# Self-attentions with two heads in the row halves and projections in one run, and a symmetric product of the context

### Which function is being tuned?

```python
# layer 0, cross-attention without a softmax over keys: so K^T V is computed through ctx^T ctx
Q = Sq @ Wq_w.T + Wq_b;  K = Sk @ Wq_w.T + Wq_b;  V = Sv @ Wq_w.T + Wq_b    # Sk = Sv = ctx, 16 heads of 64
qk = einsum('bqd,bkd->bqk', Q1, K1) / sqrt(d)
X1 = softmax(einsum('bqk,bkd->bqd', qk, V1), axis=-1)
...
# layer 1, two self-attentions of 16 heads of 16 over 256 tokens ("attn" with rotary positions, "ffn" without)
q, k, v = x @ Wq + bq, x @ Wk + bk, x @ Wv + bv
scores = einsum('bhqd,bhkd->bhqk', q, k) * hd ** -0.5
out = einsum('bhqk,bhkd->bhqd', softmax(scores), v) @ Wo + bo
```

### What does the change do?

The context product computes only the upper part of high x high (257 and 129 columns instead of twice 257), one low x high product into two banks of its own instead of two mixed ones, and then adds this product and its transpose by matmuls with the identity (`add_low`); the missing lower block comes from a transpose (`mirror`). Three buffers hold the parts instead of two, and ScalarE makes all four high parts of the next image before the exponentials.

The self-attentions hold two heads of a pair in rows 0 to 50 and 64 to 114 of a stack (three parts of 16 rows instead of four; the low x low part is left out), so the stacks are half as long. All eight projections and the values come first. One unit of the first pass is 1024 scores and one maximum instruction; two `pair` buffers serve as a ring for units, transposed maxima and transposed outputs. Maxima are turned per batch of 16 heads; 18 units stand before the second pass and 14 beside its first steps. Exponentials take 512 columns in three banks. Rows of ones come by DMA from memory instead of GpSimd memsets. The zero fill of `x_slots` reads a quarter-wide source.

```diff
-                            pe.matmul(bank[m][:, 0:D + 1], hi[:, j, mc], hi[:, j, :], start=(c == 0 and j == 0), stop=False)
-                            pe.matmul(bank[m][:, 0:D], hi[:, j, mc], lo[:, j, :], start=False, stop=False)
-                            last = pe.matmul(bank[m][:, 0:D + 1], lo[:, j, mc], hi[:, j, :], start=False,
+                            pe.matmul(bank[m][:, m * P:D + 1], hi[:, j, mc], hi[:, j, m * P:D + 1],
+                                      start=(c == 0 and j == 0), stop=False)
+                            last = pe.matmul(bank[2 + m][:, 0:D + 1], lo[:, j, mc], hi[:, j, :], start=(c == 0 and j == 0),
                                              stop=(c == NCB - 1 and j == CB - 1))
                     last.then_inc(s_gram_blk, 1)
...
+            def add_low(b):
+                pe.wait_ge(s_grame, 4 * b + 2)
+                for m in range(KT):
+                    pe.matmul(bank[m][:, m * P:D + 1], ident[:, :], low_high[:, m, m * P:D + 1], start=False, stop=False)
+                    for i in range(m, KT):
+                        last = pe.matmul(bank[m][:, i * P:(i + 1) * P], low_high[:, i, m * P:(m + 1) * P], ident[:, :],
+                                         start=False, stop=(i == KT - 1))
+                last.then_inc(s_gsym, 1)
+            def mirror(b):
+                pe.wait_ge(s_grame, 4 * b + 3)
+                pe.transpose(bank[1][:, 0:P], gram[:, 0, P:2 * P], ident[:, :]).then_inc(s_gsym, 1)
...
@@ SyncE, self_io
                 for half in range(2):
+                    bs = slice(2 * half, 2 * half + 2)
+                    for i in range(4):
+                        n, m = divmod(i, KT)
+                        sa.wait(sp, "flo", 4 * half + i + 1)
+                        for part, src in enumerate((sa.hi, sa.lo)):
+                            sp.dma_start(scr[n, part, bs, m * P:(m + 1) * P, :].rearrange("b p q -> p b q"),
+                                         src[:, half, m, n * 512:(n + 1) * 512].rearrange("p (b q) -> p b q", b=2))\
+                                .then_inc(signals["fst"].s, 16)
+                    sa.wait(sp, "fst", 128 * (half + 1))
                     for n in range(2):
-                        order, dst = (((0, 1, 0, 1), sa.q), ((0, 0, 1, 1), sa.k))[n]
+                        order, dst = (((0, 1, 0), sa.q), ((0, 0, 1), sa.k))[n]
                         for r, part in enumerate(order):
-                            for b in (2 * half, 2 * half + 1):
-                                sp.dma_start(dst[16 * r:16 * r + 16, b * H:(b + 1) * H, :],
-                                             scr[n, part].rearrange("(h d) (b q) -> b d h q", d=HD, b=B)[b])\
+                            for e in range(2):
+                                src = scr[n, part, bs].rearrange("b (h e d) q -> e d (b h) q", e=2, d=HD)[e]
+                                at = HALF * e + HD * r
+                                sp.dma_start(dst[at:at + HD, 2 * PAIRS_B * half:2 * PAIRS_B * (half + 1), :], src)\
                                     .then_inc(signals[f"qk{half}_loaded"].s, 16)
...
@@ TensorE, self_attention
+                def first_pass(b, i):
+                    g4, qt = divmod(i, 2)
+                    if i == 0 and b % 2 == 0:
+                        sa.wait(pe, f"qk{b // 2}_loaded", 16 * SELF_LOADS)
+                    to = ring_pair()
+                    for p in range(2):
+                        at = PAIRS_B * b + 2 * g4 + p
+                        for e in range(2):
+                            rws = head_rows(e, R_MAX)
+                            last = pe.matmul(to[:, e * 512 + p * S:e * 512 + (p + 1) * S], sa.q[rws, at, qt * P:(qt + 1) * P],
+                                             sa.k[rws, at, :], start=True, stop=True)
+                    last.then_inc(signals["ring"].s, 1)
...
                 for job in range(len(SELF_JOBS)):
                     project(job)
-                    if job == 5:
-                        values(range(0, 4))
-                    for i in ITEMS_AFTER.get(job, ()):
-                        first_pass(i)
-                turn_maxima(0)
-                values(range(4, T))
+                values(range(0, T))
                 sa.wait(pe, "flo", len(SELF_JOBS))
+                for b in range(2):
+                    for i in range(SELF_UNITS):
+                        first_pass(b, i)
+                        if b == 1 and i == SELF_EARLY - 1:
+                            turn_maxima(0)
+                for i in range(SELF_EARLY):
+                    first_pass(2, i)
+                turn_maxima(1)
...
+                for n in range(SELF_STEPS):
                     g, c = divmod(n, 2)
+                    if n % (SELF_STEPS // B) == 0:
+                        sa.wait(pe, "mrow", SELF_ROWS * (n // (SELF_STEPS // B) + 1))
                     if n >= 2:
-                        sa.wait(pe, "exp", n - 1)
-                    for h in range(GH):
-                        last = pe.matmul(pair[n % 2][:, h * S:(h + 1) * S], sa.k[:, g * GH + h, c * P:(c + 1) * P],
-                                         sa.q[:, g * GH + h, :], start=True, stop=True)
-                    last.then_inc(signals["s2"].s, 1)
-                    if n == SELF_MAX_STEP:
-                        turn_maxima(1)
-                    for i in items_beside(n):
-                        first_pass(i)
+                        sa.wait(pe, "exp", 2 * n - 2)
+                    scores(n, 0, 0)
+                    if n >= 1:
+                        sa.wait(pe, "exp", 2 * n - 1)
+                    scores(n, 1, 0)
+                    scores(n, 0, 1).then_inc(signals["s2"].s, 1)
+                    scores(n, 1, 1).then_inc(signals["s2"].s, 1)
+                    if n in SELF_TURN_STEP:
+                        turn_maxima(SELF_TURN_STEP[n])
+                    if unit_beside(n):
+                        b, i = unit_beside(n)
+                        first_pass(2 + b, i)
                     if n >= 1:
                         weigh(n - 1)
                     if c == 1 and g >= 1:
                         turn_out(g - 1)
...
@@ ScalarE
             for b in range(B):
                 if b + 1 < B:
-                    ctx_block_high(NCB * (b + 1))
-                    ctx_block_high(NCB * (b + 1) + 1)
+                    for c in range(NCB):
+                        ctx_block_high(NCB * (b + 1) + c)
...
-                for n in range(2 * NG):
+                for n in range(2 * SELF_STEPS):
                     sa.wait(act, "s2", n + 1)
-                    if n >= NP_:
-                        sa.wait(act, "pv", n - NP_ + 1)
-                    act.activation(pexp[n % NP_][:, :, :].rearrange("p h q -> p (h q)"), pair[n % 2][:, :], ACT.Exp,
-                                   scale=SCALE).then_inc(signals["exp"].s, 1)
+                    if n >= NUE and n % 2 == 0:
+                        sa.wait(act, "pv", (n - NUE) // 2 + 1)
+                    act.activation(unit_exp[n % NUE], bank[SCORE_BANKS[n % 3]], ACT.Exp, scale=SCALE)\
+                        .then_inc(signals["exp"].s, 1)
...
@@ SyncE, zero fill of the slots
-            sp.dma_start(x_slots.rearrange("(c p) n -> p c n", p=P),
-                         zeros[:, :].rearrange("p (o n) -> p o n", o=1).to_broadcast([P, SLOTS // P, D])).then_inc(s_xz, 16)
+            sp.dma_start(x_slots.rearrange("(p c) (a n) -> p (c a) n", p=P, a=4),
+                         zeros[:, :].rearrange("p (o n) -> p o n", o=1).to_broadcast([P, SLOTS // P * 4, D // 4]))\
+                .then_inc(s_xz, 16)
```

More of the change, by code:

```diff
@@ L91, in build @@
         mask_scr = dram("mask_scr", [NG, S2], F16)
+        ones_scr = dram("ones_scr", [1, 2 * S2], F16)
         x_slots = dram("x_slots", [SLOTS, D], F32)
         y_slots = dram("y_slots", [SLOTS, D], F32)
-        self_scr = [dram(f"self_scr{i}", [2, 2, D, NTOK], F16) for i in range(2)]
+        self_scr = [dram(f"self_scr{i}", [2, 2, B, D, S], F16) for i in range(2)]
         x = sb("x", [P, T, D])
@@ L115, in build @@
         esum = sb("esum", [P, T])
-        zeros = sb("zeros", [P, D])
+        zeros = sb("zeros", [P, D // 4])
+        ones = sb("ones", [P, 2 * S2 // P], F16)
         gate_t = sb("gate_t", [P, T, ER + ES])
@@ L321, in build @@
             ctx_sb = [sb(f"ctx_sb{i}", [P, CB, D], F32, sc) for i in range(NBUF)]
-            ctx_hi = [sb(f"ctx_hi{i}", [P, CB, D + 1], F16, sc) for i in range(2)]
-            ctx_lo = [sb(f"ctx_lo{i}", [P, CB, D], F16, sc) for i in range(2)]
+            ctx_hi = [sb(f"ctx_hi{i}", [P, CB, D + 1], F16, sc) for i in range(NPART)]
+            ctx_lo = [sb(f"ctx_lo{i}", [P, CB, D], F16, sc) for i in range(NPART)]
             q0T = sb("q0T", [P, W0 // P, NTOK], F32, sc)
@@ L539, in __init__, with unit_beside @@
                 self.s, self.each = sem("self_" + name), each
-        SELF_LOADS = 16
+        SELF_LOADS = 12
```

(162 more changed lines are left out.)

131 lines of the change are left out of this document (67 added, 64 removed).

### What did one profiled run look like?

The page is one execution under the profiler, slowest core; times in us unless marked ns, Lnnn a source line. Parts: engine busy times, 40 slices in busy tenths (PEclk is TensorE's granted clock), DMA queues, the critical chain, the costliest instruction groups (busy, mean ns, idle before and its releaser), DMA issues.

```text
span 2139.8 us, 35084 instructions
## 1 busy us (share of the span) xinstructions
PE 1764.3 (82%) x14036; PEld 970.6 (45%) x14036; DVE 1357.8 (63%) x2183; ACT 1063.1 (50%) x1834; POOL 329.7 (15%) x255
## 2 busy tenths in 40 slices
PE   7998857888779999946999999999995588757876
PEld 5566645555447888611333333333342244523442
DVE  2231353252066999769999999999926654236556
ACT  3311112666653777212999999999970044112510
POOL 3213131676503000320000000000002000200000
PEclk9998979999978999956999999999997698968968
DMA  7123010777625566255253443523002611063100
GB/s 292 47 72 133 1 38 20 224 222 234 210 98 178 197 205 211 70 100 90 55 87 75 76 86 64 98 55 75 23 1 35 78 13 40 20 83 36 41 0 20
DMA packets 134879, 198.14 MB, mean 93 GB/s; under 512 B 20886, under 2 KB 100136, under 8 KB 130476
## 3 DMA queue, kind: packets, MB, share of 16 engines
q1 hardware_dynamic: 133052, 191.56, 35.6%
q0 software_dynamic: 1664, 4.33, 0.7%
HBM read 144.55 MB, written 50.99 MB: 91 GB/s over the span
## 4 chain that ended last, share of the span: by engine, by line
DVE 41%; PE 37%; SPq 9%; DMA 5%; issue 4%; ACT 2%; POOL 2%; DVEq 0%; ACTq 0%; POOLq 0%
DVE mx_part L2088 25%; SPq L741 6%; PE pair L1471 3%; DVE w_lo L1909 2%; PE pair L1163 2%; PE bank L1130 2%; DVE mx L2178 2%; PE bank L986 2%; DMA xT<-x_slots 2%; PE bank L1266 2%; PE bank L248 2%; PE bank L1375 2%; DVE hid_lo L1990 2%; PE bank L1030 1%; PE pair L1325 1%
## 5 line engine op out<-in xcount | busy, mean ns | idle before, releaser
L1640 ACT ACTIVATE pexp_all<-bank 128x512 f32<-128x512 f32 x1024 | 551.9, 595 | 94.3 <-PE bank L1280 81.0
L2088 DVE TENSOR_REDUCE mx_part<-pair 128x2 f32<-128x1024 f32 x512 | 583.0, 1213 | 13.0 <-PE pair L1252 10.8
L1266 PE MATMUL bank<-pexp_all,vst 128*17 128x256 f32 x4096 | 321.6, 386 | 6.0 <-issue 6.0
L1252 PE MATMUL pair<-kst,qs 49*128 49x512 f16 x1024 | 210.0, 407 | 40.8 <-DVE mx_part L2088 28.0
L1280 PE MATMUL bank<-qs,kst 52*128 52x256 f16 x2048 | 203.3, 271 | 0.0
L1252 PEld LDWEIGHTS pair<-kst,qs 49*128 49x128 f16 x1024 | 50.4, 93 | 269.6 <-DVE mx_part L2088 215.0
L1280 PEld LDWEIGHTS bank<-qs,kst 52*128 52x128 f16 x2048 | 120.6, 95 | 57.0 <-ACT pexp_all L1640 18.4
L1650 ACT ACTIVATE pexp_all<-pair 128x1024 f32<-128x1024 f32 x64 | 65.5, 1024 | 151.4 <-PE pair L1395 149.9
L1266 PEld LDWEIGHTS bank<-pexp_all,vst 128*17 128x17 f32 x4096 | 68.6, 95 | 114.7 <-issue 105.0
L1163 PE MATMUL pair<-w_hi,hid_hi 128*128 128x256 f16 x368 | 101.1, 275 | 2.1 <-DVE w_lo L1909 2.1
L2178 DVE TENSOR_REDUCE mx<-bank 128x2 f32<-128x512 f32 x128 | 82.2, 685 | 31.6 <-PE bank L1347 29.5
(11 more groups left out here) (311 smaller groups left out, 3306.8 us busy)
## 6 DMA issues: line engine op xcount, KB each, us to landing
w_f<-in_w_all SPq DMA_DIRECT2D x34, 1024.0 KB, 5.7
kst<-k_scr SPq DMA_DIRECT2D x192, 128.0 KB
v_scr<-v_st SPq DMA_DIRECT2D x64, 272.0 KB, 2.6
vst<-v_scr SPq DMA_DIRECT2D x16, 1088.0 KB, 5.8
ctx_sb<-in_ctx SPq DMA_DIRECT2D x16, 1024.0 KB, 4.9
cT<-in_ctxT SPq DMA_DIRECT2D x32, 512.0 KB, 4.4
k_scr<-k_hi SPq DMA_DIRECT2D x128, 64.0 KB, 2.5
k_scr<-k_lo SPq DMA_DIRECT2D x128, 64.0 KB, 2.3
```

The lines of the kernel that those rows point to most:

```text
L1252: last = pe.matmul(pair[n % 2][:, e * 512:(e + 1) * 512], qs[g % NBK][rws, p, qt * P:(qt + 1) * P], kst[g % NBK][rws, p, kb * 512:(kb + 1) ...
L1266: last = pe.matmul(bank[3][32 * h:32 * h + HV, 0:S], vst[g % 2][:, c, h * HV:(h + 1) * HV], unit_exp[n % NUE][:, p * S:(p + 1) * S], start ...
L1640: act.activation(unit_exp[n % NUE], bank[SCORE_BANKS[n % 3]], ACT.Exp, scale=SCALE).then_inc(s_exp, 1)
L2088: dve.tensor_reduce(mx_part[:, :, 2 * p + qt, kb], pair[n % 2][:, :].rearrange("p (e k) -> p e k", e=2), X_AXIS, ALU.max).then_inc(s_mx, 1)
```

### How long did it take before?

| What | us |
|---|---|
| median of 3 runs (2142.32 to 2149.18) | 2144.0 |
| profiled execution; its span | 2141.58; 2139.8 |
| TensorE matmul busy; VectorE; ScalarE; GpSimd | 1764.3; 1357.8; 1063.1; 329.7 |
| first self-attention in the chain of waits: projections from; first maxima scores from; second pass from | 1633.96; 1674.52; 1720.87 |
| second self-attention: the same | 1881.97; 1917.34; 1956.00 |
| mean granted TensorE clock of the span | 0.902 |

### What happened to the run time?

The kernel now needs 5.5% less time.

The kernel after takes 2022.47 us (median of 8 runs, 2017.98 to 2029.8), the one before 2140.75 us (median of 8, 2134.59 to 2149.18): a ratio of 0.9449, 95% interval 0.9428 to 0.9469, or 118 us less. That is outside the predicted range of 2025 to 2085 us and 26 us more gain than the 92 us that were forecast. The profiled execution took 2025.1 us with a span of 2023.4 us; matmul, VectorE, ScalarE and GpSimd busy times are 1702.2, 1341.6, 1063.6 and 285.6 us, and the mean granted clock of the span is 0.913.

The account below looks back on a forecast made before the run. Bounds: TensorE's six full-width context products, then self-attention engines waiting for late stacks, small maxima and an open store. Savings of 25, 37 and 34 us sum to 96, less 4 for clock and queued stacks: 2052 us, range 2025 to 2085.

Parts of the forecast that it names:

- the sentence that the constant rows stand off the path: Constant rows and the larger zero fill: claimed to stand off the path, with no saving counted for them.
- the 4 us taken off for a lower clock and queued stacks: Whole kernel: 4 us subtracted from the 96 us sum of savings, for a lower clock and queued stacks.
- 37 and 34 us: Self-attentions: first saves 37 us, ending near 1741 instead of 1779.1; second some 34, from earlier loads, same units and steps.
- 14 steps at 1.7, 18 at 1.1, waits 3: First self-attention's second pass: fourteen steps beside a unit 1.7 us each, eighteen bare ones 1.1, waits 3, ending near 1741.
- the start of the maxima: First self-attention: values end near 1668, twelve loads land near 1670, then eighteen units at 1.21 us end near 1692.
- 28.8 us for the eight projections: First self-attention: eight projections at 3.6 us each, after which the values end near 1668.
- the open store: Self-attentions before the change: a 6 us store of maxima stands open before the second pass; forecast to be gone.
- its 25 us: Context product: 7 us saved for each of three images and 4 for the first, 25 us in all.
- where 4 were forecast: Context product, first image: 4 us saved, its pace being set by GpSimd.
- where 7 were forecast each time: Context product, three images: 7 us saved each, after copies, completing products and mirror give 3 us back.
- The rival named in the prediction: Self-attentions: back-to-back stores and loads queue, stacks 25 us later in each; with slower steps about 2155 us; no separate chance.
- The rival's other half: Self-attentions: ring shared by maxima, transposes and outputs serialises VectorE and TensorE, 1.5 us more in 64 steps; no separate chance.

### Why the prediction missed the size: two kinds of work were called off the path, and one was on it

**The main cause of the outcome.** The change saves 118 us: 2022.5 against 2140.8 us. Some 66 us come from the two self-attentions (33.9 and 31.9 us between their projections and their outputs), 33 to 35 us from GpSimd fills that it no longer makes, and some 21 us from the context product. With the fills alone put back, waited for by nobody, the kernel took 2055.1 us, 32.6 us more; with only the full context product put back it took 2043.2 us, 20.8 us more. The share of the self-attentions is read from the two profiles and fits what the two runs leave of the 118 us (65 us); they were not undone alone. The clock is not behind it: the granted clock in the two was 0.84 and 0.81 before and 0.85 and 0.81 after.

**The step that failed** is the sentence that the constant rows stand off the path. The change takes the rows of ones from memory by DMA instead of filling them on GpSimd, and as no engine waited for the fills, their price was put at nothing. But in the kernel before, a fill of 64 x 8192 f32 (6.92 us) starts as soon as the residual is complete, together with the normalisation, and the VectorE `tensor_scalar` on 8 columns that follows did not finish before the fill did: 5.95 us for `var_eps` and 6.00 us for `rtmp`, against 0.17 us each without fills. Ahead of the layer 1 cross-attention four fills of 3.5 to 3.7 us did the same to `var_eps` (2.15 us), `rtmp` (2.96 us) and to the eight tile operations (9.92 us, against 2.67 us for eight without fills). From the statistics on, the three places took 16.5, 28.6 and 20.6 us before, and 4.8, 17.0 and 9.0 us after: 34.8 us, which alone is more than the 26 us by which the forecast was off. The other terms went the other way or little: the self-attentions won 5 us less than forecast, the product some 4 us less, and the 4 us taken off for a lower clock and queued stacks were not lost (the granted clock of the span rose from 0.902 to 0.913). The hold-ups were visible: an 8-column operation of 6 us stands in the chain of waits of the kernel before.

**What kind of hold-up it is.** With each fill cut into eight, the same two operations took 0.48 and 0.83 us, and eight tile operations behind them 8.06 us instead of 2.67; the kernel took 2042.2 us. So what counts here is the length of one GpSimd instruction and how many VectorE operations of this kind meet one, not the bytes filled. The hold-up also picks its operations: between the two of 6 us, while the second fill ran, a reciprocal took 0.20 us and two `tensor_tensor` 0.17 us each. The Trainium skill, in "SBUF — State Buffer", section "Who interferes with whom", says that VectorE and GpSimd share one pair of ports as an exclusive lock held for a whole instruction, that `tensor_scalar` can take that pair, and that a `tensor_tensor` with both inputs in SBUF contends only with a GpSimd instruction that reads. This case's trace agrees in all three points: with 6.00 us for a `tensor_scalar` that ended within 0.05 us of the fill, and with 0.17 us for a `tensor_tensor` beside a fill, which only writes. This would have been the way to see the 35 us ahead of time.

**The self-attentions came out nearly as forecast.** Forecast were 37 and 34 us, measured 33.9 and 31.9. The order of the terms held: in the first one, first scores to second pass went from 46.4 us (1674.52 to 1720.87) to 21.7 us (1636.51 to 1658.2), since no projection stands between the maxima, one 1024-wide maximum takes 1.13 us in a row where two 512-wide ones took 1.37 to 1.4 us, and the store of the maxima no longer stands open. The second pass went from 60 to 50 us, where the forecast's own terms (14 steps at 1.7, 18 at 1.1, waits 3) add up to 46.6. Too optimistic was the start of the maxima: 41.8 us after the projections began, against 36 forecast; in the chain they follow the copy of the last values and no load of a stack. The sum had 28.8 us for the eight projections and left 5.2 for the values; they took 30.4 and 10.9 us. A run that turns the first batch's maxima late took 2032.2 us, 9.7 us more for both, where 14 to 20 were expected: the open store was priced with the old 6.16 us, and in the new layout, with half as many maxima, it stands for 1.73 us.

**The context product came out somewhat below its 25 us, and partly for another reason.** Forecast were 25 us by the end of its stage, and the two profiles show 25.1. But the first image gave 1.7 us where 4 were forecast (its projections start at 37.45 against 39.19), as four blocks of GpSimd subtractions and then copies, completion and mirror follow each other. From each image's projections to the next one's it took 60.7, 60.7 and 67.3 us before, and 53.2, 54.8 and 54.8 us after: 7.5, 5.9 and 12.5 us won, where 7 were forecast each time. The 12.5 us hold some 6 us of clock. Rows of the windows of the kernel before, then of the kernel after over its last such step, then of the run with the late turn over its middle one (us, busy us of TensorE, its weight loads, VectorE, ScalarE and GpSimd, granted clock, DMA share, GB/s):

```profile
202.70:219.80 17.10, 16.13 (x60) 13.37 (x60) 3.04 (x6) 0.00 (x0) 0.00 (x0) 0.50 0.22 77
...
174.73:229.54 54.81, 48.46 (x291) 35.59 (x291) 19.76 (x26) 6.96 (x8) 12.95 (x4) 0.97 0.36 92
...
118.44:178.83 60.39, 54.03 (x292) 39.92 (x292) 19.78 (x26) 11.59 (x11) 15.69 (x5) 0.86 0.20 70
```

For 17 us the granted clock of the kernel before was 0.50, the lower level (1.2 GHz), with TensorE busy for 16.1 of them; the steps without such a spell took 60.7 us. Two of the other profiles with the new product have a spell like it (60.4 us for that image and not 54.8), and there the last addition of the stage starts at 281.0 and 282.2 us, only 21 to 22 us ahead of the kernel before. So some 3 to 4 of the 25.1 us are luck of one profile. TensorE, with 900 columns instead of 1540 (the forecast had 1542), no longer sets the pace of an image alone: of the 15.8 us between the logits and the first transposed output, the matmuls of one block and the completing ones take 4.7, the fourth high part, the exponentials and the softmax most of the rest. One block itself took 3.1 us, as forecast.

**What was given back.** In the profiles the stretch that projects and stores the context took 4.1 us longer than before and the experts 3.8 us. The first is an effect of the shorter product: it took 292.9 us before, 293.4 us with the full product put back into the kernel after, and 295.6 to 297.0 us in the four profiles with the short one, so 2 to 4 us of the earlier arrival are absorbed there, and the changed zero fill, which the kernel with the full product has too, has no part in it; which wait absorbs it was not tried. The second is scatter: three other profiles with the short product show 310.1 to 312.5 us for the experts, where before had 311.5. The first scores of the layer 1 cross-attention wait 12.1 us behind the last query part where they waited 8.5 us; rows of ones are now loaded there, but this was not isolated.

**The rival named in the prediction**, that back-to-back stores and loads make the stacks 25 us late, did not come about in the first self-attention. In the second, the chain does pass through a load of the stacks (the first units start at 1825.1, 29 us after the projections began, against 35 us before), so that a load still sets its beginning, but earlier than it did. The rival's other half, 1.5 us more in each of 64 steps, did not come about either: the second pass of the first self-attention took 50 us where 49 were forecast. Its time was not its own sum: 50 us for late stacks and 96 us for the steps on top of 2052 give 2198 us and not 2155.

### What carries over to other kernels?

Look in the chain of waits for tiny operations with long times: an 8-column operation of 6 us was a hold-up by another engine here, and it was on the path even though no semaphore says so. Before a fill or copy on GpSimd is called free because nobody waits for it, see which VectorE operations run beside it, and let such work come by DMA, or put it beside stretches in which VectorE has only operations of the kinds that kept their times here (statistics, `reciprocal`, `tensor_tensor`); cutting it in pieces helped the first small operations and hurt the eight behind them. When a shorter matmul stage stops being the bound, the next chain in the stage sets the gain, and what a stage wins early can be partly absorbed behind it (2 to 4 us here). And before a stage's gain is read from one pair of profiles, compare the granted clock in both: one spell of 17 us at the lower level made a stage look 6 us longer.

### What did the runs show of the hardware that was not expected?

- A GpSimd fill stretched a VectorE `tensor_scalar` until the fill ended (0.17 us to 5.57 and 6.00 us), while `tensor_tensor`, `reciprocal` and the statistics beside it kept their times.
- It acts both ways: with sixteen pieces of 64 x 1024 between VectorE tile operations, the pieces took 15.54 us together, the two whole fills 13.90 us; a piece took 1.09 us beside a tile operation and 0.94 us beside statistics.
- Rows of maxima for 16 heads, written from 32 partitions into two partitions of a stack, stand in the chain for 1.73 us; rows for 32 heads from 64 partitions into one partition stood for 6.16 us.
